# Attention pass of a graph network: one head weighted on VectorE and three on ScalarE, instead of two and two

## What was changed

ScalarE weights the heads 1, 2 and 3 of every chunk instead of 2 and 3, and VectorE's instruction over four chunks weights head 0 alone instead of 0 and 1.

```
@@ ScalarE, in every slot
-                    for hd in (2, 3):
+                    for hd in (1, 2, 3):
                         ins = act.activation(row[:, hd * HD:(hd + 1) * HD], row[:, hd * HD:(hd + 1) * HD], ACT.Copy,
                                              scale=row[:, D + hd:D + hd + 1])
                     ins.then_inc(by_act, 1)
@@ VectorE, in slots 0, 4, 8 and 12
                             four = ring(z - 3 + (sl >= 8))[:, k0:k0 + U, :]
-                            part = four[:, :, 0:2 * HD].rearrange("p k (h c) -> p k h c", h=2)
-                            dve.tensor_tensor(part, part, four[:, :, D:D + 2].unsqueeze(3).broadcast_to([P, U, 2, HD]),
+                            part = four[:, :, 0:HD]
+                            dve.tensor_tensor(part, part, four[:, :, D:D + 1].broadcast_to([P, U, HD]),
                                               ALU.mult).then_inc(by_dve, 1)
```

## The computation

```
e     = leaky_relu(a_src[src] + a_dst[dst])          # one number per edge and head
p     = exp(e - max of e over the edges into dst)
out   = segment_sum(p / denom * h[src], dst)          # h[src]: 4 heads x 64 columns per edge
```

## Baseline

| | |
|---|---|
| median of three executions | 5882.95 us |
| profiled execution, its own time | 5882.97 us |
| its span | 5881.4 us |
| busy over the span: PE / DVE / ACT / POOL | 71% / 47% / 34% / 40% |
| attention pass, first L1184 to last L1204 | 301 to 1675 us |

### Its profile

How to read it: one execution, slowest core, us unless ns; L and a number is a source line. 1 busy time by engine, 2 the same in 40 slices (tenths; PEclk the granted TensorE clock), 3 DMA queues, 4 the chain that set the end, 5 groups by cost and what they waited for, 6 DMA issues and landing times. The chain is left out here.

```text
span 5881.4 us, 69602 instructions
## 1 busy us (share of the span) xinstructions
PE 4185.6 (71%) x18152; PEld 3096.4 (53%) x18152; DVE 2758.6 (47%) x7297; ACT 1982.0 (34%) x5006; POOL 2240.3 (38%) x2356
## 2 busy tenths in 40 slices
PE   3567667677723059972319999999999995739992
PEld 2344444444413048861117777777768884616551
DVE  5777777788776121114317777433333332600104
ACT  0355545555522013320016666333333332201112
POOL 0276656666667767767760000100011000030004
PEclk9766766766665559986759999999999998769996
DMA  2344464443320237752113333533353333021213
GB/s 74 108 137 122 122 207 122 122 122 105 79 75 0 73 113 215 213 168 81 32 26 95 100 100 102 181 102 102 102 167 110 96 96 100 3 87 58 86 36 94
DMA packets 622335, 608.11 MB, mean 103 GB/s; under 512 B 151624, under 2 KB 545385, under 8 KB 621955
## 3 DMA queue, kind: packets, MB, share of 16 engines
q1 hardware_dynamic: 504540, 336.87, 19.2%
q0 software_dynamic: 110320, 259.57, 15.2%
q10 hardware_dynamic: 7096, 7.33, 0.4%
HBM read 432.93 MB, written 171.37 MB: 103 GB/s over the span
## 5 line engine op out<-in xcount | busy, mean ns | idle before, releaser
L1972 PE MATMUL gl_ps<-hp,gl_wide 128*128 128x512 f32 x7203 | 1737.1, 399 | 222.6 <-ACT gl_wide L2031 216.2
L1972 PEld LDWEIGHTS gl_ps<-hp,gl_wide 128*128 128x128 f32 x7203 | 1346.7, 188 | 555.8 <-ACT gl_wide L2031 220.3
L2031 ACT CAST gl_wide<-gl_adj 128x512 fp32r<-128x512 uint8 (+2 forms) x1274 | 757.5, 596 | 998.4 <-PE gl_ps L1972 707.9
L1332 POOL DMA_INDIRECT adj<-value,place x832 | 853.6, 1026 | 334.1 <-issue 267.3
L2031 DVE CAST gl_wide<-gl_adj 128x512 fp32r<-128x512 uint8 (+2 forms) x637 | 262.0, 412 | 724.8 <-PE gl_ps L1972 665.8
L1073 PE MATMUL gs_ps<-X,gs_ohf 128*128 128x260 f32 x896 | 425.7, 598 | 179.2 <-DVE X L1184 125.1
L958 POOL DMA_INDIRECT X<-gtable,gs_idx x448 | 442.2, 987 | 240.3 <-issue 124.4
L1934 POOL DMA_DIRECT2D parts<-gl_parts x98 | 57.1, 583 | 1225.8 <-DVE gl_parts L2111 1215.2
L958 POOL DMA_INDIRECT gs_rows<-gtable,gs_idx x432 | 430.7, 997 | 235.0 <-issue 120.5
L1073 PE MATMUL gs_ps<-gs_rows,gs_ohf 128*128 128x260 f32 x864 | 401.1, 587 | 163.5 <-DVE gs_rows L1184 112.9
L2077 DVE TENSOR_TENSOR gl_cs<-gl_cs,gl_adj 128x512 f32<-128x512 f32 (+2 forms) x624 | 411.6, 660 | 61.3 <-DMA gl_adj<-adj 5.3
(11 more groups left out here) (386 smaller groups left out, 5773.8 us busy)
## 6 DMA issues: line engine op xcount, KB each, us to landing
gl_adj<-adj SPq DMA_DIRECT2D x1617, 64.0 KB, 1.9
m_w<-in_L_ffn_W SPq DMA_DIRECT2D x114, 512.0 KB, 5.1
adj<-gs_zero SPq DMA_DIRECT2D x49, 784.0 KB
parts<-gl_parts POOLq DMA_DIRECT2D x98, 384.0 KB, 3.0
hp<-parts POOLq DMA_DIRECT2D x14, 1792.0 KB
gl_own<-parts POOLq DMA_DIRECT2D x147, 128.0 KB, 3.5
n_w<-in_L_ffn_w SPq DMA_DIRECT2D x16, 1024.0 KB, 12.6
slots<-gs_zero SPq DMA_DIRECT2D x3, 4864.0 KB, 21.9
```

What stands on the lines that cost most here:

```text
L1332: pool.indirect_dma_start(entries, bass.IndirectOffsetOnAxis(g.place[:, c:c + 1].bitcast(U32), 0), g.value[:, c:c + 1], None).then_inc(g.c ...
L1972: ins = nc.tensor.matmul(ps[:, bank(n, u), :], wide[:, (NT * n + j) % WR, u * P:(u + 1) * P], hp[:, j, :], start=j == 0, stop=j == NT - 1)
L2031: copy(wide[:, t % WR, 0:cols], adj[:, t % AR, 0:cols]).then_inc(done, 1)
```

## Measured

The edit saved 0.88% of the run time.

The changed kernel takes 5830.54 us (median of four, 5828.45 to 5832.69) against 5882.35 us: ratio 0.9912, interval 0.9895 to 0.9929. That is 52 us faster, where 43 us were forecast (5840 us, within 5821 to 5860). The profiled execution took 5828.45 us with a span of 5826.9 us; the pass ends at 1623.33 + 0.43 = 1623.76 us instead of 1674.85 us, so 51.1 of its 54.5 us lie in the pass. The other 3.4 us can't be read: what stands behind the pass took from 4198 to 4216 us in the profiled executions of all the kernels here, though none of them changes anything there. So differences of a few us between whole kernels are better read from the end of the pass.

A forecast was written before the change was run, and what follows sets the result against it. VectorE was taken to pace the attention pass. Three places in 53 rounds give 42.0 us, slot 12 gives 1.1 us, the end -0.4 us: 42.7 us off 5882.97 us, so 5840 us, range 5821 to 5860 us.

The forecast's parts named there:

- VectorE paces the pass, and the instruction gets 0.264 us shorter: Attention pass: VectorE sets the 25.2 us round; L1184 loses 256 columns, worth 0.264 us at each place.
- Slots 0 and 4 pay in full: L1184 in slots 0 and 4: TensorE's products wait for it, so each place saves the full 0.264 us.
- Slot 8 pays in full: L1184 in slot 8: VectorE's following instructions wait for no other engine, so the full 0.264 us is saved.
- Slot 12 pays 0.02 us, because a register load ends with the engine: Ahead of L1110 in slot 13: register loads stay where they are, leaving 0.02 us a round, 1.1 us together.
- the first rival's reading: Slot 12: registers are loaded in time, so it gives 14.0 us instead of 1.1 us; 5827 us, chance 0.18.
- ScalarE's 880 instructions are hidden: ScalarE in each round: 3.84 us more work fits inside its 12.21 us of waits, costed at nothing.
- The end loses 0.4 us: Last two rounds of the pass: ScalarE's 17 further weightings make the pass end 0.4 us later.
- The clock gives nothing: TensorE's granted clock in the pass: stays near 0.69, no term in the sum.
- a rival of 17 us: VectorE's 1.63 us of waits for TensorE: a better clock cuts them, 17 us faster, 5823 us; chance 0.06.
- The range: Whole kernel: own range 5833 to 5849 us, 0.31 to 0.21 us a place; stretched to 5821 to 5860 for other cases.
- the granted clock: Sign, TensorE in the pass: a granted clock far from 0.69 would make the prediction wrong.
- the rest of VectorE's gaps as before: Sign, VectorE's round: apart from a new idle gap of some 0.2 us in slot 13, its gaps stay unchanged.

The follow-up runs named there:

- the kernel with slot 8 alone: Against the kernel before: the new split only for the chunks of slots 8 to 11, the old split in the other slots; 5865.41 us (0.9977).
- load1: Against the changed kernel: the four registers of slot 13 loaded in slot 1, into registers of their own; 5828.31 us (0.9912 of the kernel before).
- VectorE's part alone: Against the changed kernel: VectorE weights head 0, ScalarE only heads 2 and 3, head 1 left unweighted; 5823.65 us (0.9911 of the kernel before).
- the load ahead of slot 12: Against the changed kernel: slot 13's four registers loaded ahead of slot 12's weighting instead of behind slot 12's add; 5829.09 us (0.9919 of the kernel before).

## Looking back

### Why the prediction was right, point by point

- *VectorE paces the pass, and the instruction gets 0.264 us shorter.* Right: 0.419 us long, 0.33 to 0.34 us to the add.
- *Slots 0 and 4 pay in full.* Right in the number, 0.26 us each at an equal clock. The reason given for slot 4 was in part wrong: the 1.01 us in slot 6 is no wait for slot 4's product but VectorE's own load. The place pays because VectorE goes on to L1143 without a wait for others, because the load stands right behind L1143, and because L1146 waits, in the rounds that TensorE holds, for products that stand behind slot 4's.
- *Slot 8 pays in full.* Mostly: 0.219 us. In the 5th, 13th, 29th, 37th, 45th and 53rd round, 8 or 16 rounds apart, the stretch is 1.7 us instead of 1.4 to 1.5, and in the 28th 2.0; together that is the missing 0.04 us. In the 29th the add comes 0.51 us after L1184 instead of 0.34. The same six rounds are long in the kernel with slot 8 alone. The cause is open.
- *Slot 12 pays 0.02 us, because a register load ends with the engine.* Right: 0.034 us, with the forecast gap of 0.22 us; load1 frees the gain, which rules out the first rival's reading. Its 5827 us came closer to the measured time than the forecast did, but not for its reason.
- *ScalarE's 880 instructions are hidden.* Right so far as the rounds show it: no wait vanished, and slot 11 still starts on the add. The spare there was smaller than I reckoned: ScalarE ends 946.88 - 946.33 = 0.55 us ahead of the product, not 973.54 - 972.27 = 1.27 us. ScalarE's waits got 5.3 us smaller in the rounds shown, not 3.8; the forecast left out that the round gets shorter as well, and the two rounds differ in TensorE's clock.
- *The end loses 0.4 us.* From the last table's start to the last add's end it is 1623.76 - 1600.1 = 23.66 us, was 1674.85 - 1651.4 = 23.45 us: 0.2 us. With VectorE's part alone it is 1.6 us shorter than in the changed kernel, so ScalarE does cost something there, and the last savings, which I had not counted, make up for most of it.
- *The clock gives nothing.* This term of the sum, set to zero in the forecast and kept as a rival of 17 us, was mis-sized, and with it stood a second term that the prediction didn't have: slot 6's load, 0.79 us in most rounds before and 0.35 us after. The rival's 1.63 us of waits for TensorE counted that load as a wait, and left out the wait of L1146. A round gained 0.940 us: 0.261 + 0.261 + 0.219 + 0.034 = 0.775 from the places, 0.255 - (0.261 - 0.151) = 0.145 from the clock and slot 6's load together, 0.02 from the rest. Over 53 rounds 41.1 + 7.7 + 1.1 = 49.9 us: the places gave what was forecast (43.1 us) less slot 8's part.
- *The range.* The measured 5830.54 us lies below the 5833 to 5849 us that the forecast's own mechanism was given, and inside the stated range only because this was stretched to 5821 us for two rivals. One of them, slot 12, didn't come true; the other, a better clock, did in part, and by a path that it didn't name. That much is luck. Of the signs, the granted clock (0.72, not far from 0.69) held, and "the rest of VectorE's gaps as before" did not: slot 6's gap halved.

### What to carry to other kernels

An instruction on the pacing engine is worth its length only where the next wait stands behind it; where a register load or another chain ends at the same moment, it is worth nothing, and such a tie can be read ahead of time by following the load from where it was handed over. Loads of registers in the order of the pacing engine are real work: move them to places where that engine waits or has long instructions, and not just ahead of the next short one. A wait that the profile puts down to another engine is worth checking against that engine's end: here the product had been done for 1.3 us when the add started, and the engine's own load, listed only under its line (L826), was what it waited for. When a gain appears in a stretch that wasn't touched, sort the rounds by the granted clock, and by what the last wait ended on, before crediting the change.

### What the runs showed of the hardware that was not expected

- Which stretch of a round meets TensorE's high clock changes from kernel to kernel, and the length of the round doesn't settle it: in L1143 to L1146 the high clock met 0 of 50 rounds before (24.87 us a round), 26 in the changed kernel (23.93 us), 22 with VectorE's part alone (23.88 us), 17 with the load ahead of slot 12 (23.87 us) and 10 in load1 (23.87 us). What settles it is open. It is worth up to 0.56 us a round (2.287 against 1.727 us), as much as two of the changed instructions, where VectorE's own load is short.
- One load of four registers on VectorE took 0.34 us in the median (333 loads between 882 and 1640 us, 0.32 to 1.01 us), and 1.00 us beside the largest zeroing transfers (27 loads between 800 and 870 us). The 0.66 and 1.38 us of the prediction are the distance from an add to the L1110 behind such a load.

```profile
L826 DVEq TENSOR_LOAD <-tile_of x333: 316/341/1007, 885.1 to 1639.6; - x167
L826 DVEq TENSOR_LOAD <-tile_of x27: 340/1003/1302, 800.0 to 869.4; - x27
```
